# A new order for the first sixty operations of a routed gated block with a LoRA router

**Trace summary.** How to read it: one execution, slowest core, us unless ns; L and a number is a source line. 1 busy time by engine, 2 the same in 40 slices (tenths; PEclk the granted TensorE clock), 3 DMA queues, 4 the chain that set the end, 5 groups by cost and what they waited for, 6 DMA issues and landing times.

```text
span 196.0 us, 3771 instructions
## 1 busy us (share of the span) xinstructions
PE 183.6 (94%) x1087; PEld 103.9 (53%) x1087; DVE 143.6 (73%) x412; ACT 113.6 (58%) x210; POOL 116.4 (59%) x190
## 2 busy tenths in 40 slices
PE   6997989899999999999999999999999999999960
PEld 2383434444444454444444445567777777777730
DVE  4958889968866667999777665756877788776370
ACT  4564678564366783367666447154775777667310
POOL 5588855883476553224267656275877777775441
PEclk9969999999999999999999999999999999999995
DMA  3997527788799999355569998676699899899951
GB/s 71 376 306 230 171 85 185 187 202 150 159 195 212 214 212 203 68 106 113 100 145 209 204 245 195 114 183 167 107 115 145 132 144 117 122 139 133 134 98 66
DMA packets 59827, 31.63 MB, mean 161 GB/s; under 512 B 53105, under 2 KB 53105, under 8 KB 59810
## 3 DMA queue, kind: packets, MB, share of 16 engines
q1 hardware_dynamic: 54994, 18.58, 46.6%
q0 software_dynamic: 4816, 12.85, 30.6%
HBM read 10.71 MB, written 7.86 MB: 95 GB/s over the span
## 4 chain that ended last, share of the span: by engine, by line
PE 81%; POOL 8%; DVE 5%; issue 3%; ACT 1%; POOLq 1%
PE actT_ps L790 8%; PE y_ps L790 8%; PE z_ps L790 6%; PE ffn_b L790 6%; PE ffn_b L772 6%; PE ffn_a L772 6%; POOL xg L433 4%; PE actT_ps L795 4%; PE y_ps L795 4%; PE z_ps L795 3%; PE ffn_b L795 3%; PE ffn_b L776 3%; PE z_ps L772 3%; PE ffn_a L776 3%; PE y_ps L772 3%
## 5 line engine op out<-in xcount | busy, mean ns | idle before, releaser
L504 POOL DMA_INDIRECT out<-scaled,row_index x14 | 22.3, 1596 | 10.2 <-ACT scaled L614 4.6
L396 POOL TENSOR_SCALAR var_eps<-item_stats_t 128x1 f32<-128x1 f32 x19 | 7.7, 404 | 30.5 <-DVE item_stats_t L1124 30.2
L433 POOL DMA_INDIRECT xg<-x_rows,row_index x19 | 22.3, 1173 | 5.5 <-issue 4.2
L568 ACT ACTIVATE act_split<-act 128x512 f16<-128x512 f32 x19 | 11.9, 628 | 15.0 <-DVE act L1149 14.9
L772 PE MATMUL ffn_a<-w_split,hT 128*128 128x316 f16 x88 | 18.7, 296 | 0.0
L772 PE MATMUL ffn_b<-w_split,hT 128*128 128x314 f16 x88 | 18.4, 296 | 0.0
L446 POOL DMA_INDIRECT out<-xg,row_index x14 | 14.7, 1049 | 5.3 <-issue 3.0
L576 ACT ACTIVATE h<-xg,item_centre,item_rstd 128x512 f32<-128x512 f32 x18 | 14.5, 803 | 5.6 <-POOL item_centre L406 5.5
L790 PE MATMUL y_ps<-ct_split,actT 128*128 (+1 forms) x72 | 17.0, 379 | 0.0
L790 PE MATMUL actT_ps<-ct_split,actT 128*128 (+1 forms) x72 | 17.0, 379 | 0.0
L598 ACT ACTIVATE expd<-logits,neg_max 128x6 f32<-128x6 f32 x16 | 4.8, 300 | 18.6 <-DVE neg_max L1301 18.6
(11 more groups left out here) (230 smaller groups left out, 468.8 us busy)
## 6 DMA issues: line engine op xcount, KB each, us to landing
ct_stage<-ct SPq DMA_DIRECT2D x4, 1024.0 KB, 7.1
w_stage<-w_ffn SPq DMA_DIRECT2D x4, 315.0 KB, 3.8
hT<-h_split SPq DMA_TRANSPOSE x30, 3.8
xg<-x_rows,row_index POOLq DMA_INDIRECT x19, 4.0
actT<-act_split SPq DMA_TRANSPOSE x19, 3.8
out<-xg,row_index POOLq DMA_INDIRECT x16, 2.9
up_stage<-w_up SPq DMA_DIRECT2D x1, 224.0 KB
out<-scaled,row_index POOLq DMA_INDIRECT x14
```

The costliest lines, as they stand in the source:

```text
L433: nc.gpsimd.indirect_dma_start(cols(xg, q), None, x, bass.IndirectOffsetOnAxis(row_index[:, q:q + 1], 0)).then_inc(x_landed[q], 16)
L504: nc.gpsimd.indirect_dma_start(out, bass.IndirectOffsetOnAxis(row_index[:, q:q + 1], 0), scaled[t % 3][:], None, compute_op=ALU.add).then_ ...
L568: nc.scalar.activation(act_split[q % 2][:, 0:D], act[:], ACT.Copy).then_inc(act_hi_ready, 1)
```

**Starting point.**

| what | value |
|---|---|
| time, median of 3 runs | 198.03 us (197.71 to 198.6) |
| span of the profiled execution | 196.0 us |
| TensorE (PE) busy | 183.6 us, 94% |
| VectorE (DVE) busy | 143.6 us, 73% |
| ScalarE (ACT) busy | 113.6 us, 58% |
| GpSimd (POOL) busy | 116.4 us, 59% |
| granted clock of TensorE, tenths, first six of 40 slices | 9 9 6 9 9 9 |

**Reference program.**

```python
def _L0_xattn_ref(hidden_states, token_ids, Wg, Wu, Wd):      # Wg = Wu = Wd = ctx_2048
    tid = jnp.clip(token_ids, 0, VOCAB - 1)
    expert_ids = jnp.minimum(tid // tokens_per_expert, E - 1)   # E = 4
    for e in range(E):
        g = jax.nn.silu(jnp.einsum('bsd,fd->bsf', hidden_states, Wg[e]))
        u = jnp.einsum('bsd,fd->bsf', hidden_states, Wu[e])
        y = jnp.einsum('bsf,df->bsd', g * u, Wd[e])
        out = jnp.where((expert_ids == e)[..., None], y, out)
...
def _L0_ffn_ref(x, W_base, b_base, A_s, B_s, A_r, B_r, W_router, b_router):
    base_out = jnp.einsum('bsd,df->bsf', x, W_base) + b_base
    shared_out = (x @ A_s) @ B_s
    gates = jax.nn.softmax(x @ W_router + b_router)
    # top 2 gates weigh routed_out = sum_e w_e * (x @ A_r[e]) @ B_r[e]
    return base_out + shared_out + routed_out
...
x = x + jnp.tanh(g_xattn[0]) * _L0_xattn_ref(_layernorm(x), itok, ctx_2048, ctx_2048, ctx_2048)
x = x + jnp.tanh(g_ffn[0]) * _L0_ffn_ref(_layernorm(x), ...)
```

**Patch.** The same operations run, in another order, on all five queues; two of the written lists of dummy matmuls change in size (2, 1, 2, 5 and 3 become 2, 1, 8 and 2). GpSimd runs the roots of items 0 and 1 ahead of gather 3 and spreads the later gathers between the roots. VectorE computes the gate mask of the rows first. TensorE sums the second trace after the first transpose, moves transposes into the thirds of the gate products, and issues the first four down products in thirds, interleaved with gate products.

```diff
--- before.py
+++ after.py
@@ -30,8 +30,8 @@
 EPS = 1e-5
 TOP_K = 2
 WARM_EARLY = (6, 7, 6)
-WARM_UP = (2, 1, 2, 5)
-WARM_BETWEEN = 3
+WARM_UP = (2, 1, 8)
+WARM_BETWEEN = 2
 EXTRA_AT = 1
 EXTRA_ADD_AT = 11
 
@@ -323,10 +323,10 @@
             load_w(1)
             transpose_act(1)
             load_w(2)
+            transpose_act(2)
             transpose_h(5)
-            transpose_act(2)
+            load_w(3)
             transpose_act(3)
-            load_w(3)
             transpose_h(6)
             sp.dma_start(up_stage[0:LORA], w_up[0:LORA]).then_inc(up_loaded, 16)
             sp.dma_start(up_stage[LORA:], w_up[LORA:]).then_inc(up_loaded, 16)
@@ -451,22 +451,22 @@
             gather(0)
             gather(1)
             gather(2)
-            gather(3)
             nc.gpsimd.memset(gathered_mark[:], 0.0).then_inc(first_gathered, 1)
             item_root(0)
+            item_root(1)
+            gather(3)
+            item_root(2)
             gather(4)
-            item_root(1)
+            item_root(3)
             gather(5)
             gather(6)
-            item_root(2)
-            item_root(3)
             item_root(4)
+            gather(7)
             item_root(5)
-            gather(7)
+            scale_tables()
+            item_root(6)
             gather(8)
             gather(9)
-            item_root(6)
-            scale_tables()
             item_root(7)
             item_root(8)
             gather(10)
@@ -621,34 +621,34 @@
             ct_hi(1, 0)
             ct_hi(1, 1)
             hT_hi(0)
+            norm(1)
             ct_hi(2, 0)
-            norm(1)
-            ct_hi(2, 1)
+            hT_hi(1)
             silu_of(0)
-            hT_hi(1)
             norm(2)
             act_hi(0)
             hT_hi(2)
+            ct_hi(2, 1)
+            silu_of(1)
             norm(3)
-            silu_of(1)
+            act_hi(1)
             ct_hi(3, 0)
+            ct_hi(3, 1)
             hT_hi(3)
-            act_hi(1)
             norm(4)
             silu_of(2)
-            ct_hi(3, 1)
             hT_hi(4)
+            act_hi(2)
             norm(5)
-            act_hi(2)
             h_hi(5)
             silu_of(3)
+            act_hi(3)
+            silu_of(4)
             norm(6)
-            act_hi(3)
             h_hi(6)
-            silu_of(4)
             act_hi(4)
+            silu_of(5)
             norm(7)
-            silu_of(5)
             h_hi(7)
             act_hi(5)
 
@@ -762,9 +762,6 @@
             keep_warm(WARM_UP[1])
             gram(2)
             keep_warm(WARM_UP[2])
-            pe.wait_ge(traced, 2)
-            total(total_of(2, 1), ct_squares[:, 2:3])
-            keep_warm(WARM_UP[3])
 
             def ffn_hi_passes(ps, turn, rhs, k):
 
@@ -835,6 +832,19 @@
                 pe.wait_ge(hT_landed[q % 3], landings(DMA_FROM, q))
                 expert_hi(z_banks[q % 2], hT[q % 3], key)
                 expert_lo(z_banks[q % 2], hT[q % 3], key).then_inc(z_done, 1)
+
+            def y_hi_by_hi(q):
+                if q >= 2:
+                    pe.wait_ge(x2_ready, q - 1)
+                pe.wait_ge(actT_landed[q % 3], landings(0, q))
+                product_of_parts(y_bank(q), actT[q % 3], q, 0, 0, first=True)
+
+            def y_lo_by_hi(q):
+                product_of_parts(y_bank(q), actT[q % 3], q, 1, 0)
+
+            def y_hi_by_lo(q):
+                pe.wait_ge(ct_lo_ready, q + 1)
+                product_of_parts(y_bank(q), actT[q % 3], q, 0, 1, last=True).then_inc(y_done, 1)
 
             def product_y(q, key):
                 if q >= 2:
@@ -898,36 +908,46 @@
 
 
             transpose_h(0)
+            pe.wait_ge(traced, 2)
+            total(total_of(2, 1), ct_squares[:, 2:3])
             keep_warm(WARM_BETWEEN)
             z_hi_by_hi(0, 0)
             z_lo_by_hi(0, 0)
+            transpose_h(1)
             z_hi_by_lo(0, 0)
-            transpose_h(1)
             gram(3)
             z_hi_by_hi(1, 1)
+            transpose_h(2)
             z_lo_by_hi(1, 1)
-            transpose_h(2)
             z_hi_by_lo(1, 1)
             pe.wait_ge(traced, 3)
             total(total_of(3, 1), ct_squares[:, 3:4])
             z_hi_by_hi(2, 2)
+            z_lo_by_hi(2, 2)
             transpose_h(3)
-            z_lo_by_hi(2, 2)
+            y_hi_by_hi(0)
+            y_lo_by_hi(0)
+            y_hi_by_lo(0)
             z_hi_by_lo(2, 2)
-            product_y(0, 0)
+            z_hi_by_hi(3, 3)
             transpose_h(4)
-            z_hi_by_hi(3, 3)
+            z_lo_by_hi(3, 3)
+            y_hi_by_hi(1)
             pe.wait_ge(tables_ready, 1)
             keys = {q: key_of(q) for q in (4, 5)}
             z_hi_by_hi(4, keys[4])
-            z_lo_by_hi(3, 3)
+            y_lo_by_hi(1)
+            z_hi_by_lo(3, 3)
             z_lo_by_hi(4, keys[4])
-            z_hi_by_lo(3, 3)
+            y_hi_by_lo(1)
             z_hi_by_lo(4, keys[4])
-            product_y(1, 1)
+            y_hi_by_hi(2)
+            y_lo_by_hi(2)
             product_z(5, keys[5])
-            product_y(2, 2)
-            product_y(3, 3)
+            y_hi_by_lo(2)
+            y_hi_by_hi(3)
+            y_lo_by_hi(3)
+            y_hi_by_lo(3)
             for q in range(FIRST_STEADY, ITEMS):
                 key, y_key = key_of(q), key_of(q - LAG)
                 product_z(q, key)
@@ -1215,56 +1235,56 @@
                 dve.wait_ge(extras_added, k + 1)
 
             ct_scales(first_total_ps[:, 0:1], 0, 1, 1)
+            gates_of_rows()
             product_scales(0, 1)
             trace(1)
             ct_lo(0, 0)
             ct_scales(squares_ps[:, TOTALS_AT + 1:TOTALS_AT + 2], 1, 1, 2)
             first_rows(0)
+            ct_lo(0, 1)
+            first_rows(1)
+            first_norm()
             trace(2)
-            ct_lo(0, 1)
+            first_rows(2)
             ct_scales(squares_ps[:, TOTALS_AT + 2:TOTALS_AT + 3], 2, 1, 3)
-            first_norm()
-            first_rows(1)
+            hT_lo(0)
             ct_lo(1, 0)
-            hT_lo(0)
             ct_lo(1, 1)
-            first_rows(2)
-            ct_lo(2, 0)
+            product_scales(1, 1)
+            hT_lo(1)
             activate(0)
-            hT_lo(1)
             first_rows(3)
-            product_scales(1, 2)
             act_lo(0)
             trace(3)
+            hT_lo(2)
+            ct_lo(2, 0)
+            activate(1)
             first_rows(4)
-            hT_lo(2)
             ct_scales(squares_ps[:, TOTALS_AT + 3:TOTALS_AT + 4], 3, 1, 4)
+            act_lo(1)
             ct_lo(2, 1)
-            activate(1)
+            product_scales(2, 2)
             first_rows(5)
-            product_scales(3, 1)
             hT_lo(3)
-            act_lo(1)
+            ct_lo(3, 0)
+            activate(2)
+            ct_lo(3, 1)
+            act_lo(2)
+            hT_lo(4)
+            h_lo(5)
             first_rows(6)
-            activate(2)
-            ct_lo(3, 0)
-            hT_lo(4)
-            ct_lo(3, 1)
-            h_lo(5)
-            gates_of_rows()
-            act_lo(2)
-            activate(3)
-            act_lo(3)
-            h_lo(6)
-            first_rows(7)
             late_act_scales()
             add_product(0)
+            activate(3)
+            add_product(1)
+            act_lo(3)
+            first_rows(7)
             activate(4)
-            add_product(1)
+            h_lo(6)
             act_lo(4)
             activate(5)
+            first_rows(8)
             add_product(2)
-            first_rows(8)
             h_lo(7)
 
             def tile_stats(l):
```

**After the run.** The kernel now needs 1.4% more time.

| | before | changed |
|---|---|---|
| median time | 198.01 us (197.71 to 198.76, 6 runs) | 202.0 us (199.39 to 202.66, 6 runs) |
| span of the profiled execution | 196.0 us | 198.4 us |
| TensorE busy | 183.6 us, 94% | 185.2 us, 93% |

The changed kernel is slower by 1.4%: ratio 1.0138, 95% interval 1.0089 to 1.0186. Two of its six runs (202.40 and 202.66 us) count as slow and stand outside this ratio; the other four have a median of 200.97 us. The profiled execution took 200.19 us, so it is one of the milder ones.

What follows compares the result with a forecast made beforehand. TensorE, gapless from about 38 us with unchanged work, was taken as the bound, so only its opening idle time counts. 2.0 us of gains less 1.1 us of new waits gave net 0.9 us: 197.1 us, range 195.6 to 198.9 us.

Steps and rivals of the forecast that it cites:

- The first root comes earlier, the first norm does not, and its wait stays: Opening: first root about 0.4 us sooner than 16.03 us; first norm near 17.64 us; TensorE's 1.0 us wait kept.
- The second norm at 20.8 instead of 22.13 us: Opening, VectorE: second root follows at once, norm moves to about 20.8 us; TensorE waits of 0.5 and 0.3 us go.
- 2.0 us of gains in the opening: TensorE's opening: waits of 0.5 and 0.3 us removed, plus some 1.2 us of smaller gaps and earlier starts.
- The 1.0 us at the register loads: TensorE's opening: 1.0 us of issue wait at the keys' register loads stays, since both loads are still there.
- The y scales and the additions come forward: VectorE: gate mask falls into idle time, bringing y scales and first residual additions forward; no separate size given.
- 1.1 us of new waits at the first and the fourth down product: TensorE: first down product waits for transposed activations, landing in 3.8 us, and again at the fourth; 1.1 us lost.
- The strongest way to be slower: Opening: TensorE idles some 1.7 us after 16.5 us, clock falls, first gate product doubles; about 199.2 us; slower by over 0.5%: 0.19.

**Why the prediction was wrong.**

The prediction was 197.1 us with a range to 198.9 us, and faster was held more likely than slower; measured were 202.0 us.

**The main cause.** The fourth down product waited 3.7 us in one profile of the changed kernel and 4.4 us in another for the transposed activations of item 3, and the granted clock fell behind that wait to 0.66 on the mean of five microseconds, so that the product took 4.27 us instead of 2.60 us. Against the 2.9 us that the new opening had won by then, this leaves the first of the two profiles 2.4 us behind the kernel before; the second, with the longer wait, is 3.6 us behind. Two things came together to make the activations late. VectorE's new list puts the first residual addition, which waits for GpSimd's y scales at 40.1 us, ahead of item 3's activation, and so the transpose is issued at 43 us, 1.0 us later than with the activation first. And GpSimd's new list issues two gathers within 1.5 us ahead of that transpose, which then takes 6.9 us to land. Taking either apart removes most of the wait: with the activation put ahead of the addition TensorE did not wait there and the kernel took 196.3 us, with the second of the two gathers put later it waited 1.0 us and the kernel took 197.2 us, both faster than the kernel before (198.41 us on that chip) where the whole change is slower (201.74 us there). With both gathers put later the transpose landed in 3.1 us and this wait was gone, but the time was 200.15 us: the later gathers brought item 8's rows late, and TensorE waited 2.23 us at item 7's gate product instead. The order of the additions alone, put into the kernel before, cost 1.1% (200.38 against 198.15 us), by a wait of 1.6 us at another place, item 5's gate product.

**Step by step:**

- *The first root comes earlier, the first norm does not, and its wait stays.* The root began at 15.34 instead of 16.03 us, and the norm moved after all, from 17.64 to 17.17 us: the second item's statistics, which stand ahead of it on VectorE, were through sooner than assumed. The wait of 1.0 us was gone in one profile of the changed kernel and there again in the other.
- *The second norm at 20.8 instead of 22.13 us.* Right in direction, too small: it came at 18.96 us.
- *2.0 us of gains in the opening.* Right in direction, too small: all work ahead of the fourth down product was done 2.9 us earlier in the first profile and 2.6 us earlier in the second. The 1.0 us at the register loads, said to stay, was covered as well: no such wait is left in the first profile, 0.2 us in the second.
- *The y scales and the additions come forward.* They did, from 45.09 to 40.16 us for the first addition, but the prediction booked this as a gain and did not ask what stands behind the addition in VectorE's list. What stands there is the activation on which the fourth down product hangs.
- *1.1 us of new waits at the first and the fourth down product.* This is the step that failed. The first down product waited for nothing. The fourth was named, but sized with the median landing of the kernel before, 3.8 us, while the diff had moved two gathers into that very stretch. Measured were 3.7 to 4.4 us of wait, and 1.7 us of slow clock behind it, which the sum did not have.
- *The strongest way to be slower: the clock falls near 16.5 us after eight dummy matmuls.* The time (199.2 us) was on the right side and the place was wrong. In the first profile the clock was low from 10 to 15 us already (0.50, then 0.86 in the next five), as it was in the kernel before (0.66 from 10 to 15 us); the eight dummy matmuls ran to 17.9 us, when the first rows were there, and it cost nothing to be seen. In the second profile they ended at 16.5 us, as the prediction has it, TensorE idled for 1.05 us, and the clock did not fall (1.00 from 15 to 20 us). The fall that cost came at 50 us behind a wait for the DMA. Its price was shown by filling that wait with dummy matmuls: the clock stayed at full, the fourth down product took 2.59 us instead of 4.27 us, and the median was 200.08 us, against 201.74 us for the changed kernel on the same chip.

The clock's two levels here are 2.4 and 1.2 GHz: the twelve matmuls of the fourth down product took 2.59 us at the upper one, and 4.27 us where the clock was low for most of them. The Trainium skill, "TensorE: Matmul & The Clock Gate" (Part 1), says that the throttled state is the default and that activity releases it. At the fourth down product the trace agrees: TensorE had idled for 3.67 us when the clock fell, and a run that kept it busy through the same wait held 1.00. The opening is less plain: there the granted clock was 0.50 from 10 to 15 us while TensorE's row was busy throughout, behind small index matmuls and 0.4 us of idle time.

**What stays open.** The profiled execution of the changed kernel took 200.19 us, the median 202.0 us. A second profile, with a wait longer by 0.8 us, had a time of 201.39 us. That the length of the wait makes the spread is plausible from two profiles and not shown. The next transpose, issued 2.1 us behind, does not make the 6.9 us by itself: with both gathers moved it stood as near, and the landing was 3.1 us. Whether the gathers would do so without it was not tried.

**What to carry to other kernels.**

When an instruction list is reordered, look at what stands behind each operation that was moved forward: a waiting one holds up everything after it on its engine. Here an addition that waited for its scales held an activation whose inputs were ready 0.9 us before the addition could start; with the activation first, the third down product, which needs the addition, did not wait either. Do not size a DMA's landing by its median when the change moves other traffic: look at which issues fall beside it (two gathers 1.5 and 0.05 us ahead made 6.9 us here, where the median was 3.8 us). And price a wait on TensorE twice where it is some microseconds long, once for the wait and once for the clock that may fall behind it (3.67 and 1.67 us here); filling it with dummy matmuls gives back the second part only.

**What the runs showed of the hardware.**

The landing of one 128 x 1024 float16 transpose, item 3's activations, depends on the gathers near it, in one profile each: 3.1 us with none within two microseconds (those two stood 2.4 us and more behind it), 4.2 us with one gather issued 1.5 us ahead (and one 2.4 us behind), 6.9 us with two issued 1.5 and 0.05 us ahead (6.7 and 7.7 us in two further profiles with these distances, read from ScalarE's next use of the buffer), 4.3 us with both issued behind it, by 0.3 and 1.7 us. The loss is in the transfer and not in its start: the packets of the hardware queue began to run at about 44 us in the 6.9 us case as in the 3.1 us case. From 45 to 50 us of the changed kernel the DMA engines were busy at a share of 1.22 (a share above 1 means that packets overlapped in time) and moved 145 GB/s, and this is what the two queues had (packets, MB, share of 16 engines):

```profile
q1 hardware_dynamic: 1848, 0.50, 98.6%
q0 software_dynamic: 70, 0.22, 23.8%
```

With the gathers moved away, the transposes ran from 44 to 46.5 us like this:

```profile
q1 hardware_dynamic: 1378, 0.34, 70.9%
```

That is 0.986 x 16 x 5 us / 1848 = 43 ns of mean time for a packet of the hardware queue beside the gathers, against 0.709 x 16 x 2.5 us / 1378 = 21 ns without them. A 224 KB weight load runs on the same queue from 46.4 us on, but the packets were slow ahead of it: 193 at a share of 83.9% from 45 to 46 us, 70 ns each. How the gathers do it is not shown. In the run with the activation first, the hardware queue's packets took 52 ns each from 43 to 44 us (506 at a share of 165.4%) while the gathers' queue moved none, although its first gather had been issued at 42.29 us; so the packets of the two queues need not run side by side for this. What the runs do show is that the landing can double by gathers on another queue at a low total rate: 145 GB/s there, where the same kernel moved 290 GB/s from 10 to 15 us.
